# Token mixing of a vision tower: the low tables laid out by power or by channel

## The chip, the cores and the metric

The kernel runs on one core of one Trainium2 chip. The time is the device time of one execution in microseconds (us), the median of three runs: 1164.48, from 1164.06 to 1164.56. The engines are named as in the profile: PE is TensorE, DVE is VectorE, ACT is ScalarE, POOL is GpSimd, SP is SyncE, which here issues DMAs. SBUF is the on-chip memory of 128 partitions, PSUM the smaller memory that PE writes to.

## The reference

The input x holds, for each of 32 images and 256 channels, 64 complex coefficients. From it and from the parameters of 64 damped waves per channel the token mixing makes 512 samples of each channel:

```
dt = exp(log_dt);  w = -exp(log_w_real) + 1j*w_imag;  dtA = w*dt
Cm = Cc*(exp(dtA) - 1)/w
h  = 2*real(sum_n Cm[n]*exp(dtA[n]*l)),  l = 0..511       # (32, 256, 512)
h  = h + attention(layernorm(h))                          # 256 tokens of 512
h  = h + mixture_of_experts(layernorm(h))                 # 8 experts, best 2 of each token
```

Only the making of h in the third line is touched by the change.

## The kernel before, in words

There are three stages one after the other, each a block of its own that ends with all engines: `build_tables` makes tables of powers of exp(dtA), `mix_tokens` multiplies them out and sums over n, and `tower` does attention and experts on 32 images in a software pipeline. The partitions hold the 64 waves twice (real and imaginary part), so that a sum over the partitions on PE gives the real part.

A sample number is split as l = 128 m + 16 a1 + a0, with m below 4, a1 below 8 and a0 below 16. The factor exp(dtA l) is a product of a coarse factor (m), a high one (a1) and a low one (a0). The tables of the low factors are `lo_cos` and `lo_sin`, one value for each of the 16 powers a0 and each of 256 channels, in each partition. They are written once, at the end of `build_tables`: `lo_sin` by one DVE product of 4096 elements (L257), `lo_cos` by two POOL products of 2048 elements each (L153), the second after POOL's two products `sin_vi` and `sin_vr` (L161). DVE's last instructions of that stage are L263 (two), L265 and L267, all on tables of 2048 elements. Earlier DVE runs polynomials on 256 elements (`horner`, L172 to L174) beside POOL's first piece of `lo_cos`.

`mix_tokens` runs over 32 groups of 8 channels, each in two halves of 4 channels. The names of its steps in one group g:

- SP loads the coefficients c of a group (four DMAs of 64 KB) into one of two buffers.
- ACT's `put_stage` (L401) copies the high and coarse factors of the group from SBUF into one of two PSUM banks, the staged factors. `copy_c` (L407) copies c into the first step of p. `store` (L413) copies the finished products of a half from PSUM to `h_t`, a strided write.
- DVE's `p_start` (L439) multiplies the staged coarse factors with c, into PSUM. `p_end` (L459) adds POOL's `p_part` (L370) to it.
- DVE's `q_start` (L447), once for each half, multiplies staged high factors with `lo_cos`: for each of 4 channels and 8 high powers 16 low ones, 512 elements. `q_part` multiplies the other staged high factors with `lo_sin`: for the second half on DVE (L451), for the first half on POOL (L377, from a copy of the high factors in SBUF, `hi_b`).
- PE multiplies, for each of the 4 channels of a half, q and q_part with p and sums both in PSUM (L490).

The low factors reach L447, L451 and L377 through `low` (L324). In the tables before the change the 256 channels of one power lie side by side, so the 16 powers of one channel, which those three lines read innermost, are 1 KB apart.

The order on DVE in one group is p_end, q_start of both halves, q_part of the second half, p_start of the next group. q and q_part have one buffer for each half: a q_start waits until PE is through with the same half of the group before (`products_ready`), and so does POOL's q_part. PE's halves wait for p, q, q_part and for the bank to be stored. p, the staged factors, c and the PSUM banks of the products have two buffers each. DVE's p_end also waits on its own p_start.

Of the kernel before, what the change touches and what calls it, by code (L numbers as in the profile page):

```python
# [14 lines left out]
F32 = mybir.dt.float32  # L15
# [4 lines left out]
ALU = mybir.AluOpType  # L20
# [3 lines left out]
P = 128  # L24
FINE = 128
FINE_LO = 16
# [21 lines left out]
class Chain:  # L48
# [5 lines left out]
    def step(self, instruction, held=None):  # L54

        self.count += 1
        instruction.then_inc(self.semaphore, 1)
        self.engine.wait_ge(self.semaphore, self.start + self.count)
        if held is not None:
            self.engine.sem_inc(held, 1)  # L60
# [15 lines left out]
def build_tables(nc, D, T, sem, c_here):  # L76

    H = D["log_dt"].shape[0]
# [5 lines left out]
    HI0 = FINE_LO  # L84
    CO0 = HI0 + FINE // FINE_LO
    ALL = len(POWERS)
    LO_HALF = FINE_LO // 2

    log_dt_here = sem("log_dt_here")
    inputs_here = sem("inputs_here")  # L90
    consts_set = sem("consts_set")
# [14 lines left out]
    with nc.Block() as block:  # L106

        @block.sync
        def _(sp):

            sp.dma_start(T["logs"][:, 0:H],
                         D["log_dt"].rearrange("(a h) -> a h", a=1).to_broadcast([P, H])).then_inc(log_dt_here, DMA)
            for half in range(2):
                rows = slice(half * N, (half + 1) * N)
                sp.dma_start(T["w_imag"][rows, :], D["w_imag"][:, :]).then_inc(inputs_here, DMA)
                sp.dma_start(T["decay"][rows, :], D["log_w_real"][:, :]).then_inc(inputs_here, DMA)
            sp.dma_start(T["router_t"][:], D["router_t"].rearrange("(k p) e -> p k e", p=P)).then_inc(inputs_here, DMA)
            for g in range(2):
                load_c(sp, D, T, g, g, c_here)

        @block.gpsimd
        def _(pool):
            G = nc.gpsimd
            chain = Chain(pool, pool_chain)
            chain.step(G.memset(T["ident"][:], 0.0))
            chain.step(G.affine_select(out=T["ident"][:], in_=T["ident"][:], compare_op=ALU.not_equal, fill=1.0,
                                       base=0, pattern=[[-1, P]], channel_multiplier=1))
            chain.step(G.iota(T["ids_int"][:], pattern=[[1, T["expert_ids"].shape[1]]], base=0, channel_multiplier=0))
            G.tensor_copy(T["ident_b"][:], T["ident"][:]).then_inc(consts_set, 1)
            G.tensor_copy(T["ident16"][:], T["ident"][:]).then_inc(consts_set, 1)  # L130

            pool.wait_ge(inputs_here, 5 * DMA)
            rest = T["router_t"][:]
            for part in range(3):
                now = T["router_parts"][:, :, part, :]
                chain.step(G.tensor_copy(now, rest))
                if part < 2:
                    chain.step(G.tensor_tensor(rest, rest, now, ALU.subtract))
            G.tensor_copy(T["expert_ids"][:], T["ids_int"][:]).then_inc(consts_set, 1)
            G.memset(T["minus_half"][:], -0.5).then_inc(consts_set, 1)  # L140
            G.memset(T["quarter"][:], 0.5 * HALF_TURN).then_inc(consts_set, 1)


            pool.wait_ge(waves_ready, 1)
            hi = slice(HI0, CO0)
            G.tensor_tensor(T["cosine"][:, hi, :], T["cosine"][:, hi, :], T["size"][:, hi, :], ALU.mult)
            G.tensor_tensor(T["frac"][:, hi, :], T["frac"][:, hi, :], T["size"][:, hi, :], ALU.mult).then_inc(hi_scaled, 1)
            co = slice(CO0, ALL)
            G.tensor_tensor(T["coarse_a"], T["cosine"][:, co, :], T["size"][:, co, :], ALU.mult)
            G.tensor_tensor(T["coarse_b"][:], T["frac"][:, co, :], T["size"][:, co, :], ALU.mult)  # L150

            def low_cosines(some):
                G.tensor_tensor(T["lo_cos"][:, some, :], T["cosine"][:, some, :], T["size"][:, some, :], ALU.mult)  # L153

            pool.wait_ge(waves_ready, 2)
            low_cosines(slice(0, LO_HALF))

            pool.wait_ge(hi_scaled, 1)
            pool.wait_ge(v_known, 1)
            for to, v in (("sin_vi", "vi"), ("sin_vr", "vr")):  # L160
                G.tensor_tensor(T[to], T["frac"][:, hi, :], T[v][:].unsqueeze(1).to_broadcast([P, CO0 - HI0, H]), ALU.mult)\  # L161
                    .then_inc(sin_v_ready, 1)
            low_cosines(slice(LO_HALF, FINE_LO))

        @block.vector
        def _(dve):
            V = nc.vector
            step = Chain(dve, v_chain).step
# [85 lines left out]


            dve.wait_ge(waves_ready, 2)
            step(V.tensor_tensor(T["lo_sin"][:], T["frac"][:, 0:HI0, :], T["size"][:, 0:HI0, :], ALU.mult))  # L257


            dve.wait_ge(hi_scaled, 1)  # L260
# [35 lines left out]
def mix_tokens(nc, D, T, W, PS, sem, c_here):  # L296
# [3 lines left out]
    H = D["log_dt"].shape[0]  # L300
# [4 lines left out]
    HALF = GROUP // 2  # L305
    A1 = FINE // FINE_LO
# [15 lines left out]
        return (g - p) * 2 * DMA + 4 * DMA  # L322

    def low(table, q):  # L324
        fine = T[table][:, :, bass.ds(q * HALF, HALF)].rearrange("p a h -> p h a")
        return fine.unsqueeze(2).to_broadcast([P, HALF, A1, FINE_LO])

    def kept_high(q):
        return T["hi_b"][:, :, bass.ds(q * HALF, HALF)].rearrange("p a h -> p h a")\
# [751 lines left out]
def build(nc, D, out):  # L1081
    B, H, L = out.shape
# [6 lines left out]
    with ExitStack() as ctx:  # L1089
# [3 lines left out]
        def tiles(stack, shapes):  # L1093
            return {n: stack.enter_context(nc.sbuf_tensor(n, shape, dt)) for n, (shape, dt) in shapes.items()}

        T = tiles(ctx, {
            "h_t": ([P, B, M, H], F32),
            "router_t": ([P, LC, E], F32), "router_parts": ([P, LC, 3, E], BF16),
            "ident": ([P, P], F32), "ident_b": ([P, P], BF16), "ident16": ([P, P], F16),
            "expert_ids": ([P, E], F32), "minus_half": ([P, 1], F32),  # L1100
        })

        with ExitStack() as token_stack:
            HI = FINE // FINE_LO
            T.update(tiles(token_stack, {
                "lo_cos": ([P, FINE_LO, H], F32), "lo_sin": ([P, FINE_LO, H], F32),
                "high": ([P, 2 * HI + M - 1, H], F32), "coarse_b": ([P, M - 1, H], F32), "quarter": ([P, 1], F32),
                "signed_turn": ([P, 1], F32),
            }))
            T["hi_a"] = T["high"][:, 0:HI, :]  # L1110
            T["hi_b"] = T["high"][:, HI:2 * HI, :]
            T["coarse_a"] = T["high"][:, 2 * HI:2 * HI + M - 1, :]
            T["c"] = [token_stack.enter_context(nc.sbuf_tensor(f"c_{p}", [P, 2, GROUP, B], F32)) for p in range(2)]
            c_here = [sem(f"c_here{p}") for p in range(2)]

            flat = T["h_t"][:].rearrange("a b m h -> a (b m h)")
            at = 0
            S = dict(T)
            for n in ("logs", "k", "r", "dt", "ki", "w_imag", "decay", "re", "im", "rad", "turns", "y", "e", "s", "sh",
                      "er", "ei", "d", "t", "gr", "gi", "vr", "vi"):  # L1120
                S[n] = flat[:, at:at + H]
                at += H
            powers = FINE_LO + HI + M - 1
            for n in ("whole", "frac", "size"):
                S[n] = flat[:, at:at + powers * H].rearrange("p (a h) -> p a h", a=powers)
                at += powers * H
            for n in ("sin_vi", "sin_vr"):
                S[n] = flat[:, at:at + HI * H].rearrange("p (a h) -> p a h", a=HI)
                at += HI * H
            S["cosine"] = S["whole"]  # L1130
            S["ki"] = S["ki"].bitcast(I32)
            S["ids_int"] = flat[:, at:at + E].bitcast(I32)
            build_tables(nc, D, S, sem, c_here)
            with ExitStack() as work_stack:
                W = {n: [work_stack.enter_context(nc.sbuf_tensor(f"{n}_{p}", shape, F32)) for p in range(2)]
                     for n, shape in (("q", [P, GROUP // 2, HI, FINE_LO]), ("q_part", [P, GROUP // 2, HI, FINE_LO]),
                                      ("p", [P, M, GROUP, B]))}
                W["p_part"] = work_stack.enter_context(nc.sbuf_tensor("p_part", [P, M - 1, GROUP, B], F32))
                with ExitStack() as mix_psum:
                    PS = [mix_psum.enter_context(nc.psum_tensor(f"mix{i}", [P, 512], F32)) for i in range(4)]  # L1140
                    W["stage"] = [mix_psum.enter_context(nc.psum_tensor(f"stage{i}", [P, 512], F32)) for i in range(2)]
                    W["turned"] = mix_psum.enter_context(nc.psum_tensor("turned", [P, 1024], F32))
                    mix_tokens(nc, D, T, W, PS, sem, c_here)
# [49 lines left out]
```

## Time and profile before

| what | before |
|---|---|
| median of three runs | 1164.48 us |
| the profiled execution's own time | 1161.91 us |
| its span | 1160.1 us |
| PE busy | 1003.7 us (87%) |
| DVE busy | 962.6 us (83%) |
| ACT busy | 725.8 us (63%) |
| POOL busy | 428.8 us (37%) |

The span is the stretch that the profile covers; the execution's own time has some 1.8 us more around it. The shares are means over three stages with different limits. Tables are built until about 90 us, the mixing runs from there to about 250 us, and the tower takes the rest. Busy times of an instruction in the profile overlap the start of the next one on the same engine by some 0.08 us, so the distance from start to start is what adds up on an engine.

### The profile page before, as it was taken

Reading aid. Unit: us, or ns where it says so; the run is one execution under the profiler, and the core shown is the slowest. Engines: PE = TensorE matmul, PEld = TensorE weight load, DVE = VectorE, ACT = ScalarE, POOL = GpSimd, SP = SyncE. Lnnn points to the kernel's source line nnn. Section 1 sums busy time; section 2 is a strip of 40 time slices with the busy share of each in tenths; the row PEclk is TensorE's granted clock in tenths of the full one; section 3 lists DMA queues with packets and bytes.
Section 4 is the critical chain, followed back from the end, with each engine's and each line's share of the span. In section 5 each row is a group of like instructions: output and inputs, shape, how many; then the busy total and the mean of one; then the engine's idle time right before and its main releaser. Section 6 shows DMA issues by size and latency. Waiting matters only on the chain.

```text
span 1160.1 us, 22865 instructions
## 1 busy us (share of the span) xinstructions
PE 1003.7 (87%) x6818; PEld 605.1 (52%) x6912; DVE 962.6 (83%) x2359; ACT 725.8 (63%) x1191; POOL 428.8 (37%) x618
## 2 busy tenths in 40 slices
PE   0006888867899999999999999999999999999997
PEld 0006777753455555555555555555555555555553
DVE  8999999964788888888888888888888888888875
ACT  6404555545666767767666676777677677676653
POOL 1675555556333333333333333333333333333321
PEclk9999999988999999999999999999999999999999
DMA  1001111119001000000000011000010000000001
GB/s 33 0 0 46 53 54 53 53 41 118 19 38 47 36 36 36 36 36 36 36 36 36 36 51 48 36 36 36 36 45 36 36 36 36 36 36 36 36 19 46
DMA packets 34417, 45.19 MB, mean 39 GB/s; under 512 B 12640, under 2 KB 22240, under 8 KB 34400
## 3 DMA queue, kind: packets, MB, share of 16 engines
q1 hardware_dynamic: 24912, 41.84, 9.9%
q0 software_dynamic: 9488, 3.15, 2.5%
q8 instruction: 8, 0.13, 0.0%
q14 instruction: 9, 0.07, 0.0%
HBM read 15.09 MB, written 16.78 MB: 27 GB/s over the span
## 4 chain that ended last, share of the span: by engine, by line
PE 54%; ACT 7%; issue 7%; DVE 6%; POOL 3%; POOLq 0%; ACTq 0%; DVEq 0%
PE bank L64 12%; PE bank L756 10%; PE bank L702 5%; PE bank L777 5%; PE bank L703 5%; PE bank L704 5%; PE bank L668 4%; PE bank L669 4%; PE bank L670 4%; ACT yt L843 3%; ACT x_hi L866 2%; DVE stats L937 2%; ACT p_hi L848 2%; POOL scale L625 2%; PE bank L740 1%
## 5 line engine op out<-in xcount | busy, mean ns | idle before, releaser
L756 PE MATMUL bank<-up,yt 128*128 128x512 bf16 x961 | 232.9, 379 | 3.4
L623 POOL TENSOR_SCALAR scale<-moments 128x1 f32<-128x1 f32 x128 | 28.3, 221 | 521.6 <-DVE moments L940 518.8
L490 PE MATMUL mix<-p,q 128*128 128x128 f32 x512 | 106.1, 289 | 118.7 <-DVE q L447 118.4
L756 PEld LDWEIGHTS bank<-up,yt 128*128 128x128 f16 x1024 | 98.8, 98 | 99.9 <-DVE hidden L997 0.6
L490 PEld LDWEIGHTS mix<-p,q 128*128 128x128 f32 x512 | 78.5, 193 | 129.0 <-issue 126.9
L997 DVE SCALAR_TENSOR_TENSOR hidden<-bank,gates,silu 128x128 bf16<-128x128 f32 x512 | 140.6, 343 | 1.6 <-ACT silu L853 1.5
L848 ACT ACTIVATE p_hi<-bank 128x512 f16<-128x512 f32 x128 | 76.1, 594 | 83.3 <-PE bank L64 79.2
L777 PE MATMUL bank<-down,hidden_t 128*128 128x512 bf16 x481 | 114.6, 379 | 3.4 <-DVE hidden_t L1005 1.7
L853 ACT ACTIVATE silu<-bank 128x512 f32<-128x512 f32 x128 | 76.3, 596 | 56.0 <-PE bank L756 55.7
L957 DVE TENSOR_TENSOR p_lo<-bank,p_hi 128x512 f16<-128x512 f32 x128 | 88.2, 689 | 18.0 <-ACT p_hi L848 16.8
L702 PE MATMUL bank<-p_hi,xt_hi 128*128 128x512 f16 x256 | 98.3, 384 | 2.6 <-ACT x_hi L866 0.5
L490 PE MATMUL mix<-p,q_part 128*128 128x128 f32 x512 | 100.0, 277 | 0.0
L668 PE MATMUL bank<-x_hi 128*128 128x512 f16 x256 | 97.6, 381 | 2.2 <-ACT probs L838 1.2
L838 ACT ACTIVATE probs<-bank,neg_max 128x512 f32<-128x512 f32 x128 | 86.7, 679 | 18.2 <-DVE neg_max L944 18.2
L703 PE MATMUL bank<-p_lo,xt_hi 128*128 128x512 f16 x256 | 98.0, 383 | 0.0
L704 PE MATMUL bank<-p_hi,xt_lo 128*128 128x512 f16 x256 | 97.8, 382 | 0.0
L669 PE MATMUL bank<-x_lo,x_hi 128*128 128x512 f16 x256 | 97.3, 380 | 0.0
L670 PE MATMUL bank<-x_hi,x_lo 128*128 128x512 f16 x256 | 97.1, 379 | 0.0
L944 DVE TENSOR_REDUCE neg_max<-bank 128x1 f32<-128x512 f32 x128 | 87.8, 686 | 10.3 <-PE bank L670 9.6
L1010 DVE TENSOR_TENSOR h_t<-bank,h_t 128x512 f32 (+1 forms) x64 | 43.9, 686 | 59.6 <-PE bank L704 59.6
L413 ACT ACTIVATE h_t<-mix 128x512 f32 (+1 forms) x64 | 68.0, 1063 | 34.5 <-PE mix L490 34.3
L866 ACT ACTIVATE whole<-h_t,shift,scale 128x512 f32 (+1 forms) x64 | 52.0, 813 | 57.4 <-POOL shift L628 57.4
(152 smaller groups left out, 2247.4 us busy)
## 6 DMA issues: line engine op xcount, KB each, us to landing
out<-h_t SPq DMA_DIRECT2D x64, 256.0 KB, 2.0
h<-h_t SPq DMA_DIRECT2D x31, 512.0 KB, 2.9
c<-in_c SPq DMA_DIRECT2D x128, 64.0 KB, 2.2
up<-in_w POOLq DMA_DIRECT2D x16, 128.0 KB, 4.1
down<-in_w POOLq DMA_DIRECT2D x1, 1024.0 KB, 10.6
h_t<-in_log_dt SPq DMA_DIRECT2D x1, 128.0 KB, 2.9
h_t<-in_w_imag SPq DMA_DIRECT2D x2, 64.0 KB, 2.5
h_t<-in_log_w_real SPq DMA_DIRECT2D x2, 64.0 KB, 2.3
```

The lines of the kernel that those rows point to most:

```text
L64: return nc.tensor.matmul(out, in_, ident, is_transpose=True, start=start, stop=stop, skip_group_check=True)
L490: last = nc.tensor.matmul(PS[2 * p + s][:, h * P:(h + 1) * P], W[term][s][:, h, :, :].rearrange("p a1 a0 -> p (a1 a0)"), W["p"][p][:, :, s ...
L668: mm(bank, hi[:, rows], hi, start=(c == 0), stop=False)
L669: mm(bank, hi[:, rows], lo, start=False, stop=False)
L670: last = mm(bank, lo[:, rows], hi, start=False, stop=(c == HC - 1))
L702: mm(A[c][:], hi, W["p_hi"][:, j, :], start=(j == 0), stop=False)
L703: mm(A[c][:], hi, W["p_lo"][:, j, :], start=False, stop=False)
L704: last = mm(A[c][:], lo, W["p_hi"][:, j, :], start=False, stop=(j == LC - 1))
L756: last = mm(F[2 * half + w][:], W["yt"][:, c, 0, k, :], W["up"][:, k, half, w, :], start=(k == 0), stop=(k == LC - 1))
L777: last = mm(O_BANK[:], W["hidden_t"][:, c, e, :], W["down"][:, e, :], start=(e == 0), stop=(e == E - 1))
L848: S.activation(W["p_hi"][:, :, i * P:(i + 1) * P], A[i // 3][:].rearrange("j (k i) -> j k i", k=LC), ACT.Copy).then_inc(p_hi_ready, 1)
L997: last = V.scalar_tensor_tensor(out=W["hidden"][:, c, half * HALF + e, :], in0=F[2 * half + 1][:, e * P:(e + 1) * P], scalar=W["gates"][:, ...
```

## The change

Both low tables get their axes exchanged: [channel, power] in place of [power, channel]. The two lines that write them do so through a view (`by_power`) that has the old order of axes, so they go through the same elements in the same order and write them 64 bytes apart; the view that the mixing reads (`low`) now has the 16 powers of a channel side by side. Sizes, engines, order and waits are the same.

```diff
+    def by_power(table):
+        return T[table][:].rearrange("p h a -> p a h")
...
             def low_cosines(some):
-                G.tensor_tensor(T["lo_cos"][:, some, :], T["cosine"][:, some, :], T["size"][:, some, :], ALU.mult)
+                G.tensor_tensor(by_power("lo_cos")[:, some, :], T["cosine"][:, some, :], T["size"][:, some, :], ALU.mult)
...
-            step(V.tensor_tensor(T["lo_sin"][:], T["frac"][:, 0:HI0, :], T["size"][:, 0:HI0, :], ALU.mult))
+            step(V.tensor_tensor(by_power("lo_sin"), T["frac"][:, 0:HI0, :], T["size"][:, 0:HI0, :], ALU.mult))
...
     def low(table, q):
-        fine = T[table][:, :, bass.ds(q * HALF, HALF)].rearrange("p a h -> p h a")
-        return fine.unsqueeze(2).to_broadcast([P, HALF, A1, FINE_LO])
+        return T[table][:, bass.ds(q * HALF, HALF), :].unsqueeze(2).to_broadcast([P, HALF, A1, FINE_LO])
...
-                "lo_cos": ([P, FINE_LO, H], F32), "lo_sin": ([P, FINE_LO, H], F32),
+                "lo_cos": ([P, H, FINE_LO], F32), "lo_sin": ([P, H, FINE_LO], F32),
```

## Rows read from the trace of the kernel before

**Rows 1.** Windows: stretch; its length; busy us per engine; clock; DMA share; GB/s.

```profile
110.00:240.00 130.00, 108.74 (x861) 99.79 (x860) 124.52 (x134) 69.23 (x107) 76.14 (x54) 1.00 0.19 54
```

**Rows 2.** Waits from 110 to 240 us: who waited for whom, total, times, longest.

```profile
PE mix L490 <- DVE q L447: 21.3, 26, 0.8
```

**Rows 3.** Timeline of DVE, mixing loop: start, length, line, operation, tiles, idle before.

```profile
161.21 0.96 DVE L459 TENSOR_TENSOR p<-turned,p_part 128x768 f32<-128x768 f32 x1 [0.21 <-DVE turned L439]
162.09 1.97 DVE L447 TENSOR_TENSOR q<-stage,lo_cos 128x512 f32<-128x512 f32 x2
163.97 1.03 DVE L451 TENSOR_TENSOR q_part<-stage,lo_sin 128x512 f32<-128x512 f32 x1
164.92 0.95 DVE L439 TENSOR_TENSOR turned<-stage,c 128x768 f32<-128x768 f32 x1
166.09 0.96 DVE L459 TENSOR_TENSOR p<-turned,p_part 128x768 f32<-128x768 f32 x1 [0.21 <-DVE turned L439]
```

**Rows 4.** Timeline, start of the mixing.

```profile
93.99 0.77 PE L490 MATMUL mix<-p,q 128*128 128x128 f32 x2 [93.99 <-DVE q L447]
...
97.53 0.46 PE L490 MATMUL mix<-p,q 128*128 128x128 f32 x2
...
99.44 0.46 PE L490 MATMUL mix<-p,q 128*128 128x128 f32 x2
99.60 1.05 DVE L447 TENSOR_TENSOR q<-stage,lo_cos 128x512 f32<-128x512 f32 x1 [0.51 <-PE mix L490]
...
102.69 0.96 DVE L459 TENSOR_TENSOR p<-turned,p_part 128x768 f32<-128x768 f32 x1 [0.21 <-DVE turned L439]
```

**Rows 5.** Timeline, last group of the mixing.

```profile
243.92 0.96 DVE L459 TENSOR_TENSOR p<-turned,p_part 128x768 f32<-128x768 f32 x1
...
245.94 0.48 PE L490 MATMUL mix<-p,q 128*128 128x128 f32 x2 [0.70 <-DVE q L447]
...
247.92 0.48 PE L490 MATMUL mix<-p,q 128*128 128x128 f32 x2
```

**Rows 6.** Instructions by line and shape: busy us, mean ns; last two rows: 300 to 1100 us.

```profile
L413 ACT ACTIVATE h_t<-mix 128x512 f32 x60 | 63.8, 1064 | 29.6 <-PE mix L490 29.4 <-issue 0.2
L447 DVE TENSOR_TENSOR q<-stage,lo_cos 128x512 f32<-128x512 f32 x64 | 63.4, 1031 | 0.8 <-PE mix L490 0.8
L370 POOL TENSOR_TENSOR p_part<-coarse_b,c 128x768 f32<-128x768 f32 x32 | 47.4, 1482 | 16.4 <-DVE p L459 11.8 <-POOLq L106 4.6
L377 POOL TENSOR_TENSOR q_part<-high,lo_sin 128x512 f32 x28 | 38.7, 1383 | 44.7 <-PE mix L490 44.7
L451 DVE TENSOR_TENSOR q_part<-stage,lo_sin 128x512 f32<-128x512 f32 x32 | 33.1, 1034 | 0.0
...
L1010 DVE TENSOR_TENSOR h_t<-bank,h_t 128x512 f32 x54 | 37.0, 686 | 46.0 <-PE bank L704 46.0
...
L853 ACT ACTIVATE silu<-bank 128x512 f32<-128x512 f32 x118 | 70.3, 596 | 43.3 <-PE bank L756 43.0
```

**Rows 7.** Timeline of PE, mixing loop: the first matmuls of two halves.

```profile
163.23 0.48 PE L490 MATMUL mix<-p,q 128*128 128x128 f32 x2 [0.81 <-DVE q L447]
...
165.24 0.48 PE L490 MATMUL mix<-p,q 128*128 128x128 f32 x2
```

**Rows 8.** Timeline, end of the table building.

```profile
45.49 4.67 POOL L153 TENSOR_TENSOR lo_cos<-h_t 128x2048 f32<-128x2048 f32 x1
45.84 5.06 DVE L174 SCALAR_TENSOR_TENSOR h_t<-h_t 128x256 f32<-128x256 f32 x2
...
63.84 4.42 DVE L257 TENSOR_TENSOR lo_sin<-h_t 128x4096 f32<-128x4096 f32 x1
...
79.08 6.54 POOL L153 TENSOR_TENSOR lo_cos<-h_t 128x2048 f32<-128x2048 f32 x1
81.30 6.47 DVE L265 TENSOR_TENSOR high<-high,h_t 128x2048 f32<-128x2048 f32 x1
87.69 2.28 DVE L267 SCALAR_TENSOR_TENSOR high<-high,h_t 128x2048 f32<-128x2048 f32 x1
```

## The prediction

> **What bounds the kernel now.** I first took the busy time of the engines in the stretch of the mixing loop [rows 1]: of 130 us DVE is busy 124.5, PE 108.7, POOL 76.1, ACT 69.2. So DVE sets the pace there, PE is not far behind, and POOL and ACT have room. The waits agree: PE stands 21.3 us in that stretch for DVE's q (L447) [rows 2]. The tower behind it is held by PE (87% of the span in the page) and isn't touched, so what is won or lost up to the end of the mixing is carried over whole: the tower starts behind the end of the mixing block.
>
> The timeline of DVE shows one period of the loop, which is one group of 8 channels [rows 3]: from p_end to the first q_start 0.88 us, the two q_starts 1.88, L451 to p_start 0.95, p_start to the next p_end 1.17 (of which 0.21 is the wait for its own write). The sum is 4.88 us, and DVE waits for nobody else. Over 29 periods, from the third p_end at 102.69 to the last at 243.92 [rows 4, 5], the mean is 4.870.
>
> Three of the five DVE instructions of a period read the low tables. They take 1031 and 1034 ns for 512 elements; a DVE tensor_tensor of the tower with the same 512 elements, one input in PSUM and one in SBUF, takes 686 [rows 6]. p_start, which reads the same staged factors in PSUM with a repeated innermost element, takes 0.95 us for 768 elements [rows 3], which is 1.24 ns an element against 1.34 in the tower's row and 2.01 in L447. So the repeated PSUM input isn't what is slow. POOL tells the same: its q_part (L377), which has no PSUM input but reads lo_sin, takes 2.70 ns an element, its p_part (L370) 1.93 [rows 6]. The low tables, read with a hop of 1 KB at each element, are the common part.
>
> **The change, part by part.** No instruction, wait, DMA or queue entry is added, removed or moved; only addresses differ.
>
> (a) The 96 DVE instructions on low tables (64 of L447, 32 of L451) now read 16 neighbouring words at a time. I take the tower's 686 ns, 0.345 us less each. Bounds: 0 saved if the hop isn't the cause, and 0.345 at most, since the tower's row has no hop at all. From start to start they then take 0.60 us in place of 0.945 (half of 1.88), and DVE's own period becomes 0.88 + 3 x 0.60 + 1.17 = 3.85 us.
>
> (b) What is late next. q and q_part have one buffer per half, so q_start(1) of a group can't begin before PE is through with the second half of the group before. PE's own pace: two half groups start 1.91 us apart where PE had no operand to wait for (97.53 and 99.44) [rows 4], so PE alone needs 3.82. DVE's q began 2.07 us after the start of the half that it waited for (97.53 to 99.60) [rows 4]. And PE starts a first half 1.14 us after the first q_start (162.09 to 163.23) [rows 3, 7], which becomes 0.80. This closes a loop over two periods: q_start(1) 0.60, L451 0.60, p_start to p_end 1.17, p_end to q_start(0) 0.88, to PE's first half 0.80, to its second half 1.91, to the q_start(1) that needs the buffer 2.07. The sum is 8.03, or 4.015 us a period. It is longer than 3.85 and 3.82, so I take it: DVE will wait some 0.17 us a period for PE, which it doesn't now. With the old durations the same loop is 4.58 a period (0.94 + 0.95 + 1.17 + 0.88 + 1.14 + 2.01 + 2.07, halved), which is why it isn't seen. In steady running the two halves now start 2.01 apart (163.23 and 165.24) [rows 7]; there L451 and the first half end together, so I can't say which sets that. With 2.01 the loop gives 4.07, my upper end.
>
> (c) Queued behind that new wait on DVE are L451, p_start and the next p_end; all three are in the loop already. POOL's q_part waits for the first half and feeds the next one: 2.07 + 1.383 + 0.11 (from the end of a q at 162.09 + 1.03 to PE at 163.23) is 3.56, below 4.015 even if L377 gains nothing, so its own gain counts as nothing. It would count from 1.83 us on. ACT's 69.2 us in 130 are 2.6 us a period [rows 1], hidden under 4. The loads of c move 54 GB/s at a DMA share of 0.19 [rows 1]; at 4.015 us they need 66.
>
> (d) The sum for the mixing. 29 periods x (4.870 - 4.015) = 24.8 us. Start: the first q_start ends 0.345 earlier, PE's first half (93.99 to 97.53, slower than later ones) [rows 4] keeps its 3.54, so the second half starts at 97.19, q_start(1) of the second group at 99.26 and the third p_end 0.60 + 0.60 + 1.17 later, at 101.63 in place of 102.69: 1.1 us. Tail: p_end to PE's first half 1.68 in place of 2.02 and to the second 1.91 in place of 1.98 [rows 5]: 0.4 us. Together 26.3 us.
>
> (e) What it costs. The tables are now written with a hop of 64 bytes at each element. The trace has no such DVE write. lo_sin (L257, 4096 elements, 4.42 us) stands on DVE's chain [rows 8]. Lower end 0, if only reads pay (a gain is excluded, its input and count stay). By DVE's hopping read, 345 ns on 512 elements, it is 0.67 ns an element and 2.8 us. By ACT's hopping write, the only strided write in the trace (L413 at 1064 ns against 596 for 512 elements written in a row, L853) [rows 6], it is 0.91 ns and 3.74 us. Upper end: 2.70 ns an element, the slowest strided rate of the trace (L377), 11.06 in place of 4.42, or 6.6 us more. I take 3.74, the row that is a write.
>
> (f) lo_cos is written by POOL in two pieces of 2048 (L153), off its own critical path but not off DVE's: the piece at 79.08 and DVE's L265 each last 6.5 us, the next DVE instruction of the same size 2.28; and a pair of 256-element L174 instructions lasted 5.06 us while POOL wrote the other piece [rows 8]. Both take two SBUF inputs and evidently take turns with POOL, so each POOL piece delays DVE by as much as it grows. Bounds: 0, if the write hides behind POOL's two reads, and 1.6 us a piece by the excess of L377 over L370 (0.77 ns an element, though that is a read). Between them I take the middle, 0.8 each, 1.6 together.
>
> The net is 26.3 - 3.74 - 1.6 = 20.9 us. The profiled execution took 1161.91 us (span 1160.1), so 1141.0 for it; it stands 2.6 us below the median of 1164.48, which then becomes 1143.5.
>
> **Rivals.** *DVE stays the bound.* If PE frees its buffers sooner than the modelled ends of its matmuls say, or its halves follow closer, the loop of (b) falls below 3.85. Then 29 x 1.02 + 1.5 = 31.1 us are won in the mixing and 25.8 in all: 1138.7. For it: matmul ends are modelled, and 0.17 us is a narrow margin. Against it: the q_start at 99.60 did begin just then, behind a wait for PE [rows 4].
>
> *The hopping writes are dearer.* At the upper ends of (e) and (f), 6.6 + 3.2 = 9.8 us are lost before the mixing: 26.3 - 9.8 = 16.5, or 1148.0. For it: nothing in the trace writes at a hop as short as 64 bytes, so no row excludes it. Against it: the one strided write that is seen costs 0.91 ns an element. The Trainium skill, "Vector Engine (DVE) Microarchitecture Reference", section "Measured stream behaviour on trn2", speaks for it: it gives 1.71 ns a column for an output that jumps 4 KiB each element, but 2.50 for one that steps 24 words; an estimate by the latter puts L257 at 10.4 us, which no run here shows yet, and the sum would come out 2.3 us worse than mine.
>
> *The low read isn't the cause (slower).* If the 16-fold repetition of the staged factor in PSUM, in runs half as long as p_start's 32, made the 1031 ns, then L447 and L451 keep their time, the mixing keeps 4.87 a period, and only (e) and (f) remain: 5.3 us more, 1169.8. It decides from the point where the three instructions save less than 5.3 / 32 = 0.17 us a group, that is where L447 stays above 0.975 us. Against it: L377 is slow too and has no PSUM input [rows 6]. This is also the case in which the change doesn't do what it says.
>
> **How the numbers follow.** My forecast, 1143.5, has 0.5, with an own range of 1140 to 1147; DVE as the bound 0.22; dearer writes 0.2; the slower case 0.05; 0.03 is left for cases in between, where gain and writes nearly cancel. Best corner: DVE as the bound, with 2.8 us lost to (e) and nothing to (f), gives 1136.2 (1133.4 if all writes were free, which I leave out). Worst: a period of 4.07 (24.7 us won) and 9.8 lost give 1149.6. The range is 1136 to 1150. Faster by over 0.2% (2.3 us, about what a measurement of this kernel tells from no change) 0.93, within it 0.02, slower 0.05.
>
> **What would show it.** (a) is right if L447 and L451 last about 0.69 us. (b) is right if the period is near 4.0, and DVE's q shows waits for PE; if it is 3.85 with no such wait, the first rival holds. (e): L257 near 8.2 us; at 10 or more the second rival holds. (f): L153's pieces and L265 grow by under 1.6 us. PE's first matmul of the mixing comes some 5 us later than 93.99, its last some 21 earlier. The prediction is wrong if L447 stays at 1 us, or if the start of the mixing moves by over 10 us.

## The result and the profile after

The changed kernel takes 1145.49 us (median of four runs, 1145.38 to 1145.76), the kernel before 1164.27 beside it; the ratio is 0.984 (0.9823 to 0.9857), 18.8 us less. The forecast was 1143.5 us with a range of 1136 to 1150.

The instructions by line and shape in the first 245 us of the changed kernel [rows 6]; the lines are shifted by two or three, so that L447, L451, L377 and L257 of before are L449, L453, L379 and L260 here:

```profile
L449 DVE TENSOR_TENSOR q<-stage,lo_cos 128x512 f32<-128x512 f32 x64 | 42.4, 683 | 7.8 <-PE mix L492 7.8
L379 POOL TENSOR_TENSOR q_part<-high,lo_sin 128x512 f32 x28 | 31.1, 1110 | 38.4 <-PE mix L492 38.4
L453 DVE TENSOR_TENSOR q_part<-stage,lo_sin 128x512 f32<-128x512 f32 x32 | 21.7, 679 | 0.0
L260 DVE TENSOR_TENSOR lo_sin<-h_t 128x4096 f32<-128x4096 f32 x1 | 7.0, 7044 | 0.1
```

The three kinds of reader fell from 1031, 1034 and 1383 ns to 683, 679 and 1110; the writer of lo_sin rose from 4424 to 7044. The idle time before L449, 7.8 us behind PE, is new.

DVE in two periods of the loop [rows 3], and PE's first matmuls of the halves in the same stretch, first and second half in turn (a half is eight such rows) [rows 7]:

```profile
157.82 0.96 DVE L461 TENSOR_TENSOR p<-turned,p_part 128x768 f32<-128x768 f32 x1 [0.21 <-PE mix L492]
158.69 0.68 DVE L449 TENSOR_TENSOR q<-stage,lo_cos 128x512 f32<-128x512 f32 x1
159.68 0.69 DVE L449 TENSOR_TENSOR q<-stage,lo_cos 128x512 f32<-128x512 f32 x1 [0.31 <-PE mix L492]
160.29 0.68 DVE L453 TENSOR_TENSOR q_part<-stage,lo_sin 128x512 f32<-128x512 f32 x1
160.89 0.95 DVE L441 TENSOR_TENSOR turned<-stage,c 128x768 f32<-128x768 f32 x1
162.05 0.96 DVE L461 TENSOR_TENSOR p<-turned,p_part 128x768 f32<-128x768 f32 x1 [0.21 <-DVE turned L441]
162.93 1.28 DVE L449 TENSOR_TENSOR q<-stage,lo_cos 128x512 f32<-128x512 f32 x2
164.12 0.68 DVE L453 TENSOR_TENSOR q_part<-stage,lo_sin 128x512 f32<-128x512 f32 x1
164.72 0.96 DVE L441 TENSOR_TENSOR turned<-stage,c 128x768 f32<-128x768 f32 x1
165.88 0.96 DVE L461 TENSOR_TENSOR p<-turned,p_part 128x768 f32<-128x768 f32 x1 [0.21 <-PE mix L492]
```

```profile
157.56 0.39 PE L492 MATMUL mix<-p,q 128*128 128x128 f32 x2
...
159.50 0.48 PE L492 MATMUL mix<-p,q 128*128 128x128 f32 x2
...
161.38 0.39 PE L492 MATMUL mix<-p,q 128*128 128x128 f32 x2
...
163.74 0.48 PE L492 MATMUL mix<-p,q 128*128 128x128 f32 x2 [0.41 <-DVE q L449]
...
165.62 0.39 PE L492 MATMUL mix<-p,q 128*128 128x128 f32 x2
...
167.57 0.48 PE L492 MATMUL mix<-p,q 128*128 128x128 f32 x2
```

In every second group the second q_start waits 0.31 us for PE (159.68), in the groups between PE waits 0.41 for DVE's q (163.74). p_ends stand 4.23 and 3.83 us apart, 8.06 for two: the loop over two periods, seen as an alternation. From the third p_end (105.58) to the last (222.12) 29 periods take 116.54 us, 4.019 each.

DVE and POOL at the end of the table building [rows 8]:

```profile
64.22 7.04 DVE L260 TENSOR_TENSOR lo_sin<-h_t 128x4096 f32<-128x4096 f32 x1
...
84.19 6.53 DVE L268 TENSOR_TENSOR high<-high,h_t 128x2048 f32<-128x2048 f32 x1
90.64 2.28 DVE L270 SCALAR_TENSOR_TENSOR high<-high,h_t 128x2048 f32<-128x2048 f32 x1
```

```profile
45.80 4.74 POOL L156 TENSOR_TENSOR lo_cos<-h_t 128x2048 f32<-128x2048 f32 x1
...
64.28 17.73 POOL L164 TENSOR_TENSOR h_t<-h_t 128x2048 f32<-128x2048 f32 x2 [13.74 <-DVEq L256]
81.97 6.61 POOL L156 TENSOR_TENSOR lo_cos<-h_t 128x2048 f32<-128x2048 f32 x1
```

POOL's two pieces grew by 0.07 us each, L260 by 2.62. The stage ends 2.95 us later than before (90.64 against 87.69, each plus 2.28); 0.31 of that is there from the first microseconds, where log_dt landed later. POOL's two sine products, which run beside L260, took 17.73 us in place of 15.22, so the longer write held POOL up by 2.5 us too; that is hidden, since POOL still ends before DVE (88.58 against 92.92).

**The tower isn't the same.** PE and POOL where the tower begins, first before, then after:

```profile
251.34 1.06 PE L64 MATMUL bank<-ident,h_t 128*128 128x128 f32 x8 [1.37 <-PEq L350]
251.82 1.76 POOL L609 DMA_DIRECT2D up<-in_w  x2 [7.11 <-POOLq L350]
258.38 1.03 PE L64 MATMUL bank<-ident,x_hi 128*128 128x128 f16 x8 [5.98 <-ACT x_hi L866]
```

```profile
229.37 1.06 PE L64 MATMUL bank<-ident,h_t 128*128 128x128 f32 x8 [1.74 <-PEq L352]
231.64 1.76 POOL L611 DMA_DIRECT2D up<-in_w  x2 [8.31 <-issue]
238.21 1.03 PE L64 MATMUL bank<-ident,x_hi 128*128 128x128 f16 x8 [7.78 <-ACT x_hi L868]
```

PE starts the tower 22.0 us earlier than before, but POOL's first instruction comes 2.27 us behind PE's and not 0.48, and 1.8 us of the gain are gone by the next PE instruction. POOL waited for "issue": nothing that the profile shows. After that each image of the tower takes 27.49 us in place of 27.39 (the common distance in each trace). One image of POOL, first before, then after:

```profile
693.29 0.22 POOL L623 TENSOR_SCALAR scale<-moments 128x1 f32<-128x1 f32 x1
...
697.23 0.22 POOL L623 TENSOR_SCALAR scale<-moments 128x1 f32<-128x1 f32 x1 [2.60 <-DVE moments L940]
```

```profile
702.86 0.22 POOL L625 TENSOR_SCALAR scale<-moments 128x1 f32<-128x1 f32 x1
...
706.88 0.22 POOL L625 TENSOR_SCALAR scale<-moments 128x1 f32<-128x1 f32 x1 [2.67 <-DVE moments L942]
```

What POOL waits for there, DVE's moments, comes at the same place of the image, 3.56 us behind the first of the two rows in both kernels:

```profile
696.85 0.18 DVE L940 BATCH_NORM_AGGREGATE moments<-stats 128x2 f32<-128x6 f32 x1
```

```profile
706.42 0.18 DVE L942 BATCH_NORM_AGGREGATE moments<-stats 128x2 f32<-128x6 f32 x1
```

POOL follows DVE's start by 0.38 us before and by 0.46 after. From there on ACT, DVE and PE of that image are 0.08 us later. Nothing in the tower's source was touched.

### The profile page after: what moved, and what is told of

Its sections match the earlier page's. It is cut to its first block, busy times and chain, and to the rows that moved or that the text cites. A ratio compares the mean times of both kernels' runs of the same rounds, so it can differ in the third digit from the quotient of the medians.

```text
span 1143.7 us, 22893 instructions
## 1 busy us (share of the span) xinstructions
PE 1000.6 (87%) x6818; PEld 603.9 (53%) x6912; DVE 933.1 (82%) x2359; ACT 730.1 (64%) x1191; POOL 422.5 (37%) x618
## 4 chain that ended last, share of the span: by engine, by line
PE 54%; ACT 8%; issue 8%; DVE 6%; POOL 4%; POOLq 0%; ACTq 0%; DVEq 0%
PE bank L64 12%; PE bank L758 10%; PE bank L704 5%; PE bank L779 5%; PE bank L705 5%; PE bank L706 5%; PE bank L670 4%; PE bank L671 4%; PE bank L672 4%; ACT yt L845 3%; ACT x_hi L868 2%; DVE stats L939 2%; ACT p_hi L850 2%; POOL scale L627 2%; PE bank L742 1%
## 5 line engine op out<-in xcount | busy, mean ns | idle before, releaser
L625 POOL TENSOR_SCALAR scale<-moments 128x1 f32<-128x1 f32 x128 | 28.5, 223 | 524.9 <-DVE moments L942 522.0
L492 PE MATMUL mix<-p,q 128*128 128x128 f32 x512 | 103.8, 285 | 102.6 <-DVE q L449 102.6
L779 PE MATMUL bank<-down,hidden_t 128*128 128x512 bf16 x481 | 114.6, 379 | 3.4 <-DVE hidden_t L1007 1.7
L959 DVE TENSOR_TENSOR p_lo<-bank,p_hi 128x512 f16<-128x512 f32 x128 | 88.2, 689 | 18.2 <-ACT p_hi L850 17.1
L840 ACT ACTIVATE probs<-bank,neg_max 128x512 f32<-128x512 f32 x128 | 86.8, 680 | 18.8 <-DVE neg_max L946 18.8
L671 PE MATMUL bank<-x_lo,x_hi 128*128 128x512 f16 x256 | 97.5, 381 | 0.0
```

The source lines that it names most:

```text
L492: last = nc.tensor.matmul(PS[2 * p + s][:, h * P:(h + 1) * P], W[term][s][:, h, :, :].rearrange("p a1 a0 -> p (a1 a0)"), W["p"][p][:, :, s ...
L671: mm(bank, hi[:, rows], lo, start=False, stop=False)
L779: last = mm(O_BANK[:], W["hidden_t"][:, c, e, :], W["down"][:, e, :], start=(e == 0), stop=(e == E - 1))
```

## The experiments

The theory after the result: the neighbouring reads make the gain, the loop through the buffer of the second half sets the new period, the hopping write of lo_sin costs DVE 2.6 us. Open was where some 5 us of it went in the tower. "Before" ran beside the runs: 1163.89 us in the first four, 1164.17 in the others.

**The reads alone**, with the writes in a row again:

```diff
-        return T[table][:].rearrange("p h a -> p a h")
+        return T[table][:].rearrange("p h a -> p (h a)").rearrange("p (a h) -> p a h", a=FINE_LO)
```

> The read side of the change alone: the mixing reads 16 neighbouring words as in the changed kernel, but both tables are written in a row as before, so their values stand in the wrong places and the output is another one. My theory (gain from the reads, a separate price for the hopping writes): lo_sin's product goes from 7.04 back to 4.42 us, POOL's two lo_cos pieces stay near 4.7 and 6.6, the period of the mixing stays 4.02; the time is 2.6 to 2.8 us below the changed kernel, near 1142.8. Rival (POOL's hopping writes cost DVE as well, as my 0.8 us a piece said): 4 us or more below it, under 1141.5.

1141.47 us, ratio to before 0.9808 (0.9795 to 0.9822), 4.0 below the changed kernel. L260 took 4.42 us, POOL's pieces 5604 ns on the mean in place of 5670, the period 4.020. Between the profiled executions lie 4.7 us. 2.6 of them are from the writes; the rest lies outside them: log_dt's late arrival (0.3 us, not there in this run), PE's slow first matmuls, which ended earlier here (the third p_end 10.04 us behind the first, in the changed kernel 10.86), and 0.9 us in the tower's first image. So the price of the writes is 2.6; by the total alone the rival would have passed, by its mechanism (POOL's pieces) it fell.

**The writes alone**, on the kernel before:

```diff
+    def by_power(table):
+        return T[table][:].rearrange("p a h -> p (a h)").rearrange("p (h a) -> p a h", a=FINE_LO)
...
-                G.tensor_tensor(T["lo_cos"][:, some, :], T["cosine"][:, some, :], T["size"][:, some, :], ALU.mult)
+                G.tensor_tensor(by_power("lo_cos")[:, some, :], T["cosine"][:, some, :], T["size"][:, some, :], ALU.mult)
...
-            step(V.tensor_tensor(T["lo_sin"][:], T["frac"][:, 0:HI0, :], T["size"][:, 0:HI0, :], ALU.mult))
+            step(V.tensor_tensor(by_power("lo_sin"), T["frac"][:, 0:HI0, :], T["size"][:, 0:HI0, :], ALU.mult))
```

> The write side of the change alone on the kernel before: both tables are written with a hop of 64 bytes, the mixing reads with a hop of 1 KB as before, so values stand in the wrong places and the output is another one. My theory: the time is 2.6 to 2.8 us above the kernel before, near 1167, with L257's product at 7.0 us, and the q instructions stay at 1031 ns with a period of 4.87. Rival (the mere exchange of the axes makes the mixing faster, whatever the hop of the reads): below the kernel before.

1167.15 us, ratio 1.0026 (1.0015 to 1.0036): 3.3 us slower. L260 took 7.06, the q instructions 1031 and 1036 ns, the period 4.869. As the theory has it, but for some 0.5 us in the total; the first p_end comes 2.97 us later, 0.35 of it from log_dt. A new layout without neighbouring reads gains nothing.

**Only lo_cos relaid**:

```diff
-            step(V.tensor_tensor(by_power("lo_sin"), T["frac"][:, 0:HI0, :], T["size"][:, 0:HI0, :], ALU.mult))
+            step(V.tensor_tensor(T["lo_sin"][:], T["frac"][:, 0:HI0, :], T["size"][:, 0:HI0, :], ALU.mult))
...
     def low(table, q):
...
+        if table == "lo_sin":
+            fine = T[table][:, :, bass.ds(q * HALF, HALF)].rearrange("p a h -> p h a")
...
-                "lo_cos": ([P, H, FINE_LO], F32), "lo_sin": ([P, H, FINE_LO], F32),
+                "lo_cos": ([P, H, FINE_LO], F32), "lo_sin": ([P, FINE_LO, H], F32),
```

> Only lo_cos is kept channel by channel; lo_sin is written and read as before. My theory: DVE's q_start takes 683 ns, DVE's q_part stays at 1034 and POOL's at 1383. By DVE's own instructions the period is 0.88 + 1.20 + 0.945 + 1.17 = 4.195; the loop over two periods through PE's second half gives (8.07 + 0.345) / 2 = 4.21, about the same. So 4.2, which is 29 x 0.18 = 5.2 us more than the changed kernel, less 2.6 for lo_sin's product: near 1148. Rival (the gain of each instruction counts in full on DVE, no loop): period 3.85 + 0.345 = 4.195 as well; this run does not tell these two apart. Rival (POOL's q_part in the old time becomes the bound): 4.4 or more, above 1153.

1144.23 us, ratio 0.9827 (0.9814 to 0.9841). The period was 4.208, as expected, and the total 3.8 us below what I expected. Half of the change is thus no slower than all of it. The trace says why, in the main: POOL's first instruction of the tower stood 0.48 us behind PE's, and an image took 27.41 us. In both the tower ran as before the change. PE's slow first matmuls also ended earlier (the third p_end 10.04 us behind the first, for 10.86). In this kernel POOL's loop reads lo_sin by the old form.

**Another order on DVE**, to open the loop over two periods:

```diff
                 q_start(0)
+                if not last:
+                    p_start(g + 1, 1 - p)
                 q_start(1)
                 q_part(1)
-                if not last:
-                    p_start(g + 1, 1 - p)
```

> The changed kernel with one order on DVE altered: p_start of the next group stands between the two q_starts instead of at the end. It takes p_start out of the way between q_start of the second half and the next group, and p_end no longer follows directly on its own p_start. My theory (the period of 4.02 is the loop over two periods through the buffer of the second half): the loop falls to about 3.45, DVE's own sum to 3.64, and PE's own pace sets the period: 1.78 from a first to a second half and 2.05 from there to the next first half, 3.83. That is 29 x 0.19 = 5.5 us less, near 1140. Rival (4.02 is PE's own pace): no change, 1145.5. Rival (DVE's order with p_start last is what feeds PE in time; the later q_part of the second half now holds PE): slower than 1145.5.

1136.44 us, ratio 0.9769 (0.9756 to 0.9782), clear of the changed kernel's interval and 9.0 us below its median. DVE and PE of one period:

```profile
153.03 0.95 DVE L461 TENSOR_TENSOR p<-turned,p_part 128x768 f32<-128x768 f32 x1
153.89 0.68 DVE L449 TENSOR_TENSOR q<-stage,lo_cos 128x512 f32<-128x512 f32 x1
154.49 0.96 DVE L441 TENSOR_TENSOR turned<-stage,c 128x768 f32<-128x768 f32 x1
155.56 0.69 DVE L449 TENSOR_TENSOR q<-stage,lo_cos 128x512 f32<-128x512 f32 x1
156.17 0.68 DVE L453 TENSOR_TENSOR q_part<-stage,lo_sin 128x512 f32<-128x512 f32 x1
156.77 0.95 DVE L461 TENSOR_TENSOR p<-turned,p_part 128x768 f32<-128x768 f32 x1
```

```profile
153.35 0.48 PE L492 MATMUL mix<-p,q 128*128 128x128 f32 x2
...
157.09 0.48 PE L492 MATMUL mix<-p,q 128*128 128x128 f32 x2
```

The period is 3.738, 0.28 less: 29 x 0.28 = 8.1 us. PE has no idle time left in the loop (busy 95.0 us of the 95 from 110 to 205). So 4.02 was neither PE's own pace nor DVE's; the loop was the bound. PE's own pace is 3.74, not 3.83. The rows of the changed kernel have 1.88 us from a first to a second half and 1.95 from there to the next first one (163.74, 165.62, 167.57), not the 1.78 and 2.05 of the expectation, with the same sum. The 1.95 was partly a wait for DVE.

**POOL's place in its program.** The changed kernel executes 22893 instructions, the one before 22865. The compiled order of POOL shows where the 28 are: two register instructions in the loop that runs 14 times, one in front of each of its two q_parts. In the old layout both operands of L377 used one channel offset; in the new one lo_sin's offset is 16 times that, and is computed. All later instructions of POOL stand two places further on. First, two places more in the kernel before:

```diff
+            unused = T["h_t"][:].rearrange("a b m h -> a (b m h)")
+            for place in (32000, 32016):
+                G.memset(unused[:, place:place + 1], 0.0)
             G.memset(T["minus_half"][:], -0.5).then_inc(consts_set, 1)
```

> The kernel before with two small memsets more on POOL, early in the table building where POOL waits for ACT anyway. They do no work that counts; what they change is that all later instructions of POOL stand two places further on, as they do in the changed kernel, whose POOL loop has one more register instruction in each of its two halves. My theory (the place of POOL's instructions sets the 0.09 us more per image in the tower, and the 1.8 us by which POOL's first instruction of the tower is late): 32 x 0.09 + 1.8 = 4.6 us slower, near 1168.5, with an image period of 27.48. Rival (the tower is slower by something that the new layout or the denser mixing brings): no change, 1163.9 and 27.40.

1168.65 us, ratio 1.0038 (1.0024 to 1.0052): 4.5 us slower, by two tiny memsets that do no work. The image period is 27.48, and POOL's first load is late again (PE's first matmul of the tower is at 252.62):

```profile
255.09 1.00 POOL L612 DMA_DIRECT2D up<-in_w  x1 [9.50 <-issue]
```

Then two places fewer in the changed kernel, by moving two memsets to DVE:

```diff
-            G.memset(T["minus_half"][:], -0.5).then_inc(consts_set, 1)
-            G.memset(T["quarter"][:], 0.5 * HALF_TURN).then_inc(consts_set, 1)
...
+            V.memset(T["minus_half"][:], -0.5).then_inc(consts_set, 1)
+            V.memset(T["quarter"][:], 0.5 * HALF_TURN).then_inc(consts_set, 1)
             V.memset(T["signed_turn"][0:N, :], -TURN).then_inc(consts_set, 1)
```

> The changed kernel with two constant memsets moved from POOL to DVE at the start of the table building, so that POOL's tower stands where it stood before the change. My theory: 4.6 us faster than the changed kernel, near 1140.9, image period 27.40, POOL's first load of the tower 0.5 us behind PE's first matmul and not 2.3. Rival (layout or denser mixing): no change, 1145.5.

1141.63 us, ratio 0.9811 (0.9797 to 0.9824), 3.9 below the changed kernel; the two intervals just touch, so the rows have to decide. The image period is back at 27.40 (the wait of L625 2.58 us in place of 2.67), and the entry of the tower is as before:

```profile
228.09 1.76 POOL L611 DMA_DIRECT2D up<-in_w  x2 [6.16 <-POOLq L352]
```

```profile
227.61 1.06 PE L64 MATMUL bank<-ident,h_t 128*128 128x128 f32 x8 [1.37 <-PEq L352]
```

With the layout unchanged, the place alone switches both effects, in both kernels. All ten traces sort by it. In the kernels with the two places more (the changed one, the reads alone, the other order, PE kept busy, and the one before with two memsets) POOL's first instruction of the tower comes 2.2 to 2.5 us behind PE's, and an image takes 27.48 or 27.49. In the five others it is 0.48, and 27.39 to 27.41. Compiled, POOL's program has 258 or 259 instructions in the first five and 256 in the others; no run tells at which length the effects begin.

The trace also has rows for the queues that carry instructions. In the slower five a packet of queue q14 moves 0.5 to 0.8 us behind PE's first matmul of the tower, and POOL begins 1.7 to 1.9 us behind the packet (229.9 and 231.64 in the changed kernel). In the others it moves 1.0 to 1.3 us after POOL has begun (253.1 and 251.82 before). So a fetch of instructions is the likely cause of the late start; whose instructions the packet holds, no row says. For the images this doesn't serve: from 390 to 1080 us no packet moves on these queues, neither in the kernel before nor in the changed one. What costs the 0.08 us there stays open.

**All together**, with lo_sin's hopping write given to ACT:

```diff
-            step(V.tensor_tensor(by_power("lo_sin"), T["frac"][:, 0:HI0, :], T["size"][:, 0:HI0, :], ALU.mult))
+            step(V.tensor_tensor(T["frac"][:, 0:HI0, :], T["frac"][:, 0:HI0, :], T["size"][:, 0:HI0, :], ALU.mult))
+            V.sem_inc(sin_scaled, 1)
...
+            act.wait_ge(sin_scaled, 1)
+            S.activation(by_power("lo_sin"), T["frac"][:, 0:HI0, :], ACT.Copy)
```

> The changed kernel with three edits: p_start between the two q_starts, the two memsets moved from POOL to DVE, and lo_sin made by a product in place on DVE (4.42 us) which ACT, idle then, copies into the new layout. By my theory they add up: 1136.4 for the order, less 4.6 for POOL's place, less 2.6 for the hopping write taken off DVE: 1129. Rival (ACT's copy, some 7 us, takes the place of DVE's write, or the places of other engines' instructions move and give something back): 1132 or more.

1129.25 us, ratio 0.9702 (0.9689 to 0.9716), the fastest version here: 16.2 us below the changed kernel. The three edits add up. ACT and DVE side by side:

```profile
63.93 4.42 DVE L261 TENSOR_TENSOR h_t<-h_t 128x4096 f32<-128x4096 f32 x1
...
68.44 7.17 ACT L300 ACTIVATE lo_sin<-h_t 128x4096 f32<-128x4096 f32 x1 [25.01 <-DVEq L262]
```

**PE kept busy before the mixing**, with matmuls on the identity:

```diff
+        @block.tensor
+        def _(pe):
+            pe.wait_ge(consts_set, 2)
+            pe.wait_ge(sin_v_ready, 2)
+            for _ in range(45):
+                nc.tensor.matmul(T["warm_bank"][:, 0:P], T["ident"][:], T["ident"][:], start=True, stop=True)
```

> The changed kernel with 45 matmuls on the identity in the table building, from the end of POOL's second sine product on, into a bank that nobody reads, so that PE isn't idle before the mixing. My theory (PE's first two half groups are slow because PE was idle before them): they take 1.8 us each and not 3.5 and about 2.7, the third p_end comes 2.7 us earlier, and the time is near 1142.8. Rival (they are slow for another reason, such as the first pass through PE's instructions): no change, 1145.5. PE's place of instructions moves here too, which could add or take something in the tower; the image period tells.

1147.09 us, ratio 0.9847 (0.9831 to 0.9863): nothing gained, and whether a PE kept busy to the end would gain isn't settled. The 45 matmuls ended at 94.86 and held the end of the table stage back by 1.9 us (first p_end 96.65 against 94.72). PE was then idle for 3.6 us and was slow again: pairs 0.43 us apart from 98.46 to 104.6. The windows of that run show the granted clock at 1.00 until 97.5, with PE idle since 94.86, at 0.50, which is 1.2 of 2.4 GHz, from 98.0 to 104.6, and at 1.00 behind 104.8. So the slow matmuls there are those of the lower clock. In the changed kernel's trace the same slow pairs stand under a clock of 1.00, as do the first warming ones (19 matmuls in 4.15 us from 81.8, 60 in 6.66 from 88.2); so the clock of PE's first stretch can't be read from these windows:

```profile
98.40:102.00 3.60, 3.54 (x16) 3.57 (x17) 2.83 (x4) 0.30 (x1) 0.83 (x1) 0.50 0.32 80
102.00:104.60 2.60, 2.60 (x14) 2.60 (x14) 0.69 (x1) 1.07 (x1) 2.31 (x2) 0.50 0.31 85
104.80:108.00 3.20, 3.20 (x31) 3.20 (x30) 2.54 (x4) 2.44 (x4) 0.72 (x2) 1.00 0.01 3
```

## Why the prediction held, and which of its steps did not

The total came out 2.0 us above the forecast, inside its own narrow range, but as a sum of errors of both signs. Set against the profiled execution of before (the changed kernel's own profiled execution took 1145.49 us, 16.4 less):

| step | forecast | in the traces |
|---|---|---|
| table building | +5.3 | +2.64 (and 0.31 from log_dt) |
| start of the mixing | -1.1 | -0.06 |
| 29 periods | -24.8 | -24.7 |
| last p_end to the tower | -0.4 | -0.17 |
| entry of the tower | 0 | +1.8 |
| first image and image period in the tower | 0 | +3.8 |

In the last row 0.9 us arose in the tower's first image. The granted clock stood at 0.50 for 17.1 us between 205 and 340 us in the changed kernel and for 13.6 in the one before, which goes with it, though no run isolates it. The other 2.9 us grew image by image. Such stretches move the totals of runs as well. In the profiled executions of the writes alone, lo_cos alone, both POOL runs and all together the clock fell to 0.50 for some 3.4 us, 24 to 21 us before the end, behind a wait of PE, and the end came 1.2 to 1.7 us later for it; those of before and after don't have it. A run's total can miss the sum expected of it by as much.

- **(a), the reads:** right, 683 and 679 ns for 686. The first and the second experiment show that reads and writes act apart.
- **(b), the loop:** right in the period (4.019 for 4.015) and in its kind, which the new order on DVE shows by opening it. Its terms were near too: from PE's first half to its second it is 1.88 us (159.50 to 161.38) for 1.91, and the q_start that waits for a half begins 2.12 us after that half's start (157.56 to 159.68) for 2.07. What PE alone needs was read too high, 3.82 for the 3.74 that the other order on DVE shows.
- **(d), the start:** mis-sized. I kept PE's slow first half at 3.54 us; in the changed kernel PE's slow matmuls went on for 5.9 us (96.54 to about 102.4), over most of two halves, and took the gain. In other runs here the slow stretch lasted from 3.1 us (the writes alone) to 6.2 (the last experiment). What decides its length in a run stays open.
- **(e), lo_sin's write:** mis-sized, 2.62 for 3.74. DVE's own hopping read (2.8) would have been the better row than ACT's write. The rival of dearer writes fell: L260 took 7.04 us, where that rival wanted 10 or more. The Trainium skill, "Vector Engine (DVE) Microarchitecture Reference", section "Measured stream behaviour on trn2", gives 2.50 ns a column for an output that steps 24 words and 1.71 for one that jumps 4 KiB each element. This step of 16 words took 7044 ns for 4096 elements, 1.72 each, next to the price of the large jump; no run here has a step of 24 words.
- **(f), lo_cos:** mis-sized, 0.07 us a piece for 0.8. POOL's write at a hop costs it next to nothing; its read at a hop cost 0.27 us in 1.38.
- **The step that failed** is the premise of part two: "No instruction, wait, DMA or queue entry is added", and with it "isn't touched" of the tower. POOL got two register instructions in its loop. They show no cost where they stand (the period came out as forecast), but moved POOL's later instructions by two places, which cost 3.9 to 4.5 us by the two runs on POOL's place: 1.8 to 2 at the entry of the tower and some 2.5 over the images, and PE's own start of the tower moved by 0.37 (7.79 us behind the last p_end for 7.42 in the kernel before, 6.88 for 7.25 in the changed one). The errors in (e) and (f), 2.4 us to the good after the late log_dt, hid a part of it, and so did the reference: the profiled execution of before is 2.4 us faster than the median beside it.

## What to carry to other kernels

Ask of each operand how far apart its neighbouring elements lie: here, at 4-byte elements, a hop at every element cost DVE half as much again or a little more, read (1031 for 683 ns) or written (7044 for 4424), and POOL a quarter more on reads (1383 for 1110). When one engine's instructions get shorter, write down the loop through its single buffers before taking the sum of its instructions as the new bound; here that loop was 0.17 us longer, and another order on the engine opened it. A change of addresses can add register instructions: compare the executed count and the length of each engine's program, and where a stage that wasn't touched changes its pace, look for the engine whose wait grew.

## What the runs showed of the hardware

- Two instructions more or fewer ahead on POOL made an image of the tower 0.08 to 0.09 us longer or shorter and delayed POOL's first instruction after the mixing by 1.8 to 2 us, in two pairs of kernels (27.39 against 27.48, 27.49 against 27.40); lo_cos alone, without the two, had 27.41.
- PE's granted clock was at 0.50 (1.2 GHz) from 98.0 us on in the last experiment, with PE idle since 94.86, although it had worked for 13 us before that.
- At the end of the tower eight matmuls (L779) took 3.28 us at a clock of 0.50 and 1.89 at 1.00, both times behind a wait of 2.49 us for POOL (in the run with two places fewer on POOL, and in the kernel before, where they are L777).
- A hop of 64 bytes on DVE's output cost 0.64 ns an element more than writing in a row (7044 against 4424 ns for 4096; POOL's sine products ran beside it in both), a hop of 1 KB on an input 0.68 (1031 against 683 for 512). ACT's copy with the 64-byte hop took 1.75 ns an element in all (7.17 us for 4096).
